# Joining the second half of one mixture-of-experts stage, a norm and linear attention into one stage that works on token rows, batch by batch

**Profile.** The page is one execution under the profiler, slowest core; times in us unless marked ns, Lnnn a source line. Parts: engine busy times, 40 slices in busy tenths (PEclk is TensorE's granted clock), DMA queues, the critical chain, the costliest instruction groups (busy, mean ns, idle before and its releaser), DMA issues. The chain is left out here.

```text
span 1016.5 us, 15552 instructions
## 1 busy us (share of the span) xinstructions
PE 773.2 (76%) x5586; PEld 697.1 (69%) x5586; DVE 571.3 (56%) x1277; ACT 429.9 (42%) x795; POOL 310.0 (30%) x240
## 2 busy tenths in 40 slices
PE   0850899799699998746269999952148898699997
PEld 0640888798698898635169999951118797488774
DVE  2512555446635545441859999933365536477876
ACT  1462444443535324165046666611057362444430
POOL 2304111112111112132068888737654000300111
PEclk9975899899899999865579999985578999699999
DMA  5213111102010110077013232213210000200000
GB/s 143 78 54 88 23 27 43 23 2 46 23 24 24 46 23 1 2 218 244 0 53 95 84 89 89 78 52 84 80 52 1 1 1 2 83 16 16 20 22 19
DMA packets 46850, 52.55 MB, mean 52 GB/s; under 512 B 12122, under 2 KB 37184, under 8 KB 46648
## 3 DMA queue, kind: packets, MB, share of 16 engines
q1 hardware_dynamic: 38836, 39.40, 13.4%
q0 software_dynamic: 4960, 11.07, 4.1%
q10 hardware_dynamic: 2980, 1.10, 0.5%
HBM read 40.27 MB, written 11.13 MB: 51 GB/s over the span
## 5 line engine op out<-in xcount | busy, mean ns | idle before, releaser
L73 PE MATMUL front_pj<-front_x_hi,front_w_lo 128*128 128x330 f32 (+1 forms) x320 | 100.5, 314 | 12.4 <-DVE front_value L807 10.7
L74 PE MATMUL front_pj<-front_x_lo,front_w_hi 128*128 128x330 f32 (+1 forms) x320 | 96.9, 303 | 0.0
L75 PE MATMUL front_pj<-front_x_hi,front_w_hi 128*128 128x330 f32 (+1 forms) x320 | 96.8, 302 | 0.0
L1458 POOL DMA_INDIRECT ffn_arena<-y_dram,ffn_gate_source x50 | 67.6, 1352 | 42.9 <-DVE ffn_gate_source L1350 31.2
L73 PEld LDWEIGHTS front_pj<-front_x_hi,front_w_lo 128*128 128x128 f32 x320 | 63.7, 199 | 16.0 <-DVE front_value L807 12.6
L587 POOL TENSOR_TENSOR front_scratch<-front_query_t,h 128x1100 f32<-128x1100 f32 x16 | 40.4, 2528 | 108.8 <-PE front_att L1116 108.8
L1466 POOL TENSOR_TENSOR ffn_w_lo<-ffn_raw,ffn_w_hi 128x1024 fp32r<-128x1024 f32 x25 | 59.9, 2395 | 24.9 <-ACT ffn_w_hi L1540 13.2
L2260 DVE SCALAR_TENSOR_TENSOR ffn_acc<-ffn_ob,ffn_gate_cw,ffn_acc 128x256 f32<-128x256 f32 (+1 forms) x126 | 60.9, 483 | 10.8 <-PE ffn_ob L75 7.0
L74 PEld LDWEIGHTS front_pj<-front_x_lo,front_w_hi 128*128 128x128 f32 x320 | 63.5, 198 | 0.2
L579 POOL TENSOR_TENSOR front_value_dec<-front_value,front_scratch 110x512 f32<-110x512 f32 x16 | 17.0, 1060 | 151.8 <-PE front_ts L1100 124.3
L75 PEld LDWEIGHTS front_pj<-front_x_hi,front_w_hi 128*128 128x128 f32 x320 | 63.2, 198 | 0.0
(11 more groups left out here) (336 smaller groups left out, 2308.6 us busy)
## 6 DMA issues: line engine op xcount, KB each, us to landing
h<-decay_rows_dram SPq DMA_DIRECT2D x16, 550.0 KB, 4.9
ffn_raw<-in_L_ffn_W SPq DMA_DIRECT2D x16, 512.0 KB, 8.2
places_dram<-ffn_arena SPq DMA_DIRECT2D x25, 256.0 KB, 2.1
y_dram<-ffn_arena SPq DMA_DIRECT2D x4, 550.0 KB
ffn_raw<-in_L_ffn_expert_w SPq DMA_DIRECT2D x8, 256.0 KB, 5.0
out<-ffn_out SPq DMA_DIRECT2D x14, 128.0 KB
rows<-in_txt SPq DMA_DIRECT2D x4, 330.0 KB
front_value<-in_L_attn_Wq SPq DMA_DIRECT2D x4, 256.0 KB, 3.9
```

The lines of the kernel that those rows point to most:

```text
L73: nc.tensor.matmul(out, w_lo, x_hi, start=first, stop=False)
L74: nc.tensor.matmul(out, w_hi, x_lo, start=False, stop=False)
L75: return nc.tensor.matmul(out, w_hi, x_hi, start=False, stop=last)
L1458: nc.gpsimd.indirect_dma_start(out=xg[i % NX][:, o], out_offset=None, in_=m.y_dram, in_offset=bass.IndirectOffsetOnAxis(ap=router.source[: ...
```

**Starting point.**

| | us |
|---|---|
| median of 3 runs | 1016.18 |
| profiled execution, its own time | 1018.27 |
| span of its profile | 1016.5 |
| TensorE (PE) busy | 773.2 (76%) |
| VectorE (DVE) busy | 571.3 (56%) |
| ScalarE (ACT) busy | 429.9 (42%) |
| GpSimd (POOL) busy | 310.0 (30%) |

**Task.**

```python
# layer 0, end: each token adds its two weighted experts
h = h + y + sum_k weight[k] * expert_out[place[k]]
# layer 1, linear attention, 16 heads of 16
x = layernorm(h)
q = elu(x @ Wq + bq) + 1
k = elu(x @ Wk + bk) + 1
v = x @ Wv + bv
kv = einsum("bhsd,bhse->bhde", k, v)
attn = einsum("bhsd,bhde->bhse", q, kv)
h = h + (attn * sigmoid(x @ Wg + bg)) @ Wo + bo
# layer 1, flat experts
x = layernorm(h)
p = softmax(x @ gate_w + gate_b); keep p >= 0.1, renormalised
h = h + sum_e p[e] * (x @ expert_w[e] + expert_b[e])
```

**Patch.**

- The expert stage of layer 0 ends with its last store. `place`, `weight` and `rows` live on into the attention stage.
- The attention stage gathers, adds, and norms on token rows (`bn_stats`, Ln, Exp, one scaled copy), transposes the normed rows, and makes keys and values token-major in one product with 512 columns per tile. Queries and gates stay feature-major. The output product is token-major and is added to `rows`. All of it goes sequence by sequence: while sequence b is projected, sequence b+1 is added and normed.
- The sums go to `y_dram`, a tensor in HBM that layer 0 used before, and the last stage loads its rows from there. Its logits come from the normed and split x.
- The low parts of the attention weights move from GpSimd to VectorE; the class `Norm` goes.

```diff
 stage_hidden_experts, GpSimd, VectorE, ScalarE and TensorE: the end goes
-                for s in two:
-                    pool.wait_ge(ys_stored[s], stored_of(s))
-                pool.wait_ge(router.place_ready, 1)
-                for t in range(T):
-                    if t >= NY:
-                        pool.wait_ge(both_added, t - NY + 1)
-                    for k in range(2):
-                        nc.gpsimd.indirect_dma_start(
...
 stage_linear_attention, orders and banks
+    PJ = turns(0)
+    for b in range(B):
+        PJ += [("kv", t) for t in TILE(b)] + queries(b) + outputs(b - 1) + gates(b) + mixes(b, 0) + turns(b + 1) + mixes(b, 1)
+    PJ += outputs(B - 1)
...
-    NPJ, NTS = 4, 2
+    NPJ, NP = 6, 10
...
 SyncE
+                for b in range(B):
+                    wait_taken(sp, ("o", b * NCH + NCH - 1))
+                    sp.dma_start(m.y_dram[b * SP:(b + 1) * SP].rearrange("(c p) d -> p c d", p=CH), rows[:, b * NCH:(b + 1) * NCH]).then_inc(stored, 16)
+                sp.wait_ge(stored, 16 * B)
...
 GpSimd
+                def gather(b):
+                    for t in TILE(b):
+                        if t >= NP:
+                            pool.wait_ge(both_added, t - NP + 1)
+                        for k in two:
+                            nc.gpsimd.indirect_dma_start(
...
+                gather(0)
...
+                gather(1)
+                for b in range(B):
+                    add_bias(b)
+                    if b + 2 < B:
+                        gather(b + 2)
...
 ScalarE
+                for kind in MATS:
+                    round_weights(kind)
+                normalise(0)
+                for t in TILE(0):
+                    round_x(t)
+                act.wait_ge(bias_ready, 1)
+                for b in range(B):
+                    for t in TILE(b):
+                        key_exponential(t)
+                        if t == b * NCH and b > 0:
+                            high_part(b - 1)
+                    for i in range(4):
+                        keep_query(b, i)
+                    if b + 1 < B:
+                        normalise(b + 1)
+                    for use in gates(b):
+                        keep_gate(use)
+                    if b + 1 < B:
+                        for t in TILE(b + 1):
+                            round_x(t)
+                high_part(B - 1)
...
 VectorE
+                for t in TILE(0):
+                    add_first(t)
+                    add_second(t)
+                statistics(0)
+                for n, kind in enumerate(MATS):
+                    dve.wait_ge(rounded, n + 1)
+                    nc.vector.tensor_tensor(w_lo[:, :, AT[kind]], raw[:, :, AT[kind]], w_hi[:, :, AT[kind]].bitcast(F32),
+                                            ALU.subtract).then_inc(split, 1)
+                shifts(0)
+                for t in TILE(0):
+                    split_x(t)
...
+                for b in range(B):
+                    tiles = TILE(b)
+                    for c, t in enumerate(tiles):
+                        keep_kv(t)
+                        if b + 1 < B:
+                            add_first(t + NCH)
+                        if c > 0:
+                            keep_key(t - 1)
+                        if b > 0 and c == 2:
+                            low_part(b - 1)
+                        if b + 1 < B:
+                            add_second(t + NCH)
+                    keep_key(tiles[-1])
+                    if b + 1 < B:
+                        statistics(b + 1)
+                    for i in range(4):
+                        keep_query(b, i)
+                    for _, t in outputs(b - 1):
+                        add_output(t)
+                    if b + 1 < B:
+                        shifts(b + 1)
+                    keep_state(b)
+                    for use in mixes(b, 0):
+                        mix(use)
+                    if b + 1 < B:
+                        for t in TILE(b + 1):
+                            split_x(t)
+                    for use in mixes(b, 1):
+                        mix(use)
+                low_part(B - 1)
+                for _, t in outputs(B - 1):
+                    add_output(t)
...
 TensorE
+                def keys_and_values(t):
+                    b, c = divmod(t, NCH)
+                    bank = take(("kv", t))
+                    if t == 0:
+                        pe.wait_ge(split, 2)
+                    wait_taken(pe, ("x", t))
+                    at = slice(c * CH, (c + 1) * CH)
+                    for kc in range(KC):
+                        last = product(nc, bank[0:CH, :], (x_hi[b % 2][:, kc, at], x_lo[b % 2][:, kc, at]),
+                                       (w_hi[:, kc, 0:KV], w_lo[:, kc, 0:KV]), kc == 0, kc == KC - 1)
+                    last.then_inc(pj_full, 1)
...
 stage_flat_experts
+                def load_rows(g):
+                    whole = [t for t in group(g) if tokens[t] == P]
+                    sp.dma_start(h_rows[:, whole[0]:whole[-1] + 1],
+                                 m.y_dram[whole[0] * P:(whole[-1] + 1) * P].rearrange("(t p) d -> p t d", p=P)).then_inc(rows_loaded[g], 16)
...
-                def turn_rows(g):
...
-                        for kc in range(KC):
-                            nc.tensor.transpose(to[0:n, kc * P:(kc + 1) * P], m.h[:, kc, at], m.ident[:])
...
+                def logits(g):
+                    to = take("logits", g)
+                    pe.wait_ge(gate_ready, 3)
                     for t in group(g):
+                        pe.wait_ge(x_split, t + 1)
                         for kc in range(KC):
+                            x = (x_hi[g % 2][:, t % TG, kc], x_lo[g % 2][:, t % TG, kc])
+                            last = product(nc, to[:, t % TG * E:(t % TG + 1) * E], x, (gate_hi[:, kc], gate_lo[:, kc]), kc == 0, kc == KC - 1)
+                    last.then_inc(logits_full, 1)
```

More of the change, by code:

```diff
@@ L90, in after @@
         eng.wait_ge(sem, value)
[L93 to L261, removed]
-        for i in range(NG):
-            self.add_squares(pool, i)
-        low_part_of_weights()
-        for i in range(len(self.LOW_BY_VECTOR), NG):
-            self.low_part_by_pool(pool, i)
@@ L1360, in stage_hidden_experts @@
     NX = 3
-    NY = 4
     with ExitStack() as ctx:
@@ L1448, in _ @@
                     sp.dma_start(m.places_dram[i * SLOTS:(i + 1) * SLOTS].rearrange("(o p) d -> p o d", p=P), ys[i % 2]).then_inc(ys_stored[i % 2], 16)
+                for s in two:
+                    sp.wait_ge(ys_stored[s], stored_of(s))
             @block.gpsimd
@@ L1750, in stage_linear_attention, with queries, gates, outputs @@
-    ELU = [u for u in PJ if u[0] == "in" and u[2] in "kq"]
-    NPJ, NTS = 4, 2
+    AT = {kind: slice(n * D, (n + 1) * D) for n, kind in enumerate(MATS)}
+    TILE = lambda b: [b * NCH + c for c in range(NCH)]
+    HALVES = [(mc, n) for mc in range(KC) for n in range(NPC)]
+    def queries(b):
+        return [("q", b, mc, n) for mc, n in HALVES]
+    def gates(b):
+        return [("g", b, mc, n) for mc, n in HALVES]
+    def outputs(b):
+        return [("o", t) for t in TILE(b)] if b >= 0 else []
@@ new lines, in turns, with mixes, by_act @@
+    def turns(b):
+        return [("x", t) for t in TILE(b)] if b < B else []
+    def mixes(b, mc):
+        return [("a", b, mc, n) for n in range(NPC)]
+    PJ = turns(0)
+    for b in range(B):
+        PJ += [("kv", t) for t in TILE(b)] + queries(b) + outputs(b - 1) + gates(b) + mixes(b, 0) + turns(b + 1) + mixes(b, 1)
+    PJ += outputs(B - 1)
+    PJ_AT = {use: n for n, use in enumerate(PJ)}
+    def by_act(use):
+        return use[0] in "qg"
+    PJ_COUNT, counts = {}, {True: 0, False: 0}
@@ L1752, in stage_linear_attention @@
+    for use in PJ:
+        counts[by_act(use)] += 1
+        PJ_COUNT[use] = counts[by_act(use)]
     with ExitStack() as ctx:
         sb, ps, sem = open_stage(nc, ctx, "attn1")
-        m.x_hi, m.x_lo = (sb(n, [P, KC, NT], F32R) for n in ("x_hi", "x_lo"))
         two = range(2)
-        raw = sb("raw", [P, 5, KC, D])
-        w_hi = sb("hi", [P, 5, KC, D], F32R)
-        w_lo = sb("lo", [P, 5, KC, D], F32R)
-        bias = sb("bias", [P, 5, KC])
+        rows = m.rows
+        raw = sb("raw", [P, KC, len(MATS) * D])
+        w_hi = sb("hi", [P, KC, len(MATS) * D], F32R)
+        w_lo = sb("lo", [P, KC, len(MATS) * D], F32R)
+        kv_bias = sb("kv_bias", [CH, KV])
+        out_bias = sb("out_bias", [CH, D])
+        bias = sb("bias", [P, 2, KC])
@@ L1769, in stage_linear_attention @@
-        rows = [sb(f"rows{s}", [CH, NCH, 2 * D]) for s in two]
-        kv = [sb(f"kv{s}", [P, KC, P]) for s in two]
-        mixed = [sb(f"mixed{s}", [P, KC, SP]) for s in two]
-        mixed_hi = [sb(f"mixed_hi{s}", [P, KC, SP], F32R) for s in two]
-        mixed_lo = [sb(f"mixed_lo{s}", [P, KC, SP], F32R) for s in two]
+        picked = sb("picked", [CH, NP, 2, D])
+        stats = sb("stats", [CH, T, 6])
```

(242 more changed lines are left out.)

309 lines of the change are left out of this document (71 added, 238 removed).

**After the run.** Faster: a run takes 5.2% less time than it did.

The changed kernel takes 964.32 us (median of 4 runs, 961.95 to 968.77) against 1016.23 us before (median of 4 runs): 51.9 us less, a ratio of 0.9483 with a 95% interval from 0.9461 to 0.9506.

A forecast was written before the change was run, and what follows sets the result against it. It took the gathering stretch as TensorE almost idle, and the attention and last stage as bound by TensorE. Terms: -54 + 10 + 8 - 1.5 = -37.5, so 978 us, between 963 and 996.

The forecast's parts named there:

- gathers and adds beside the products: Attention stage: a quarter of the gathers stay ahead of the first projection; the loop then also adds, norms and splits.
- The first attention product comes 54 us earlier: Last expert store to first product: 6 us landing and barrier, ten gathers in 13, adds through transposes 13; product near 710.
- TensorE stands almost idle: Before the change, last store of expert rows at 678.1 us to first attention projection at 764.5: 86 us.
- The loop grows from 101 to 111 us: Attention loop: 27 us for three sequences, 21 for the last, 3 for slow clock, 6.5 for last output.
- VectorE's share: Attention loop, per sequence: ten adds at 0.48, five biased copies at about 0.69, some thirty others near 0.4, about 23 us.
- Handing over through HBM costs 8 us: Attention to last stage: an added store, and a load behind the barrier, cost about 8 us more.
- The last stage gains 1 to 2 us: Last stage: trades transposes and logits for logits alone, 1 to 2 us less.
- The engines could alternate inside a sequence: Rival, attention loop: VectorE's 23 and ScalarE's 19 us add to 42 a sequence; loop about 170, kernel about 1037; slower 0.04.

**Why the prediction held, and where it was off.**

The main cause is the overlap. With all gathers and adds put ahead of the loop again the kernel took 999.09 us instead of 964.32, so about 35 of the 51.9 us gained, give or take the 2 us between two sessions, are the gathers and adds of three sequences that run while TensorE projects another (in the traces: the first product 39.9 us later, the loop 4.4 shorter). Hiding the norm gives another 4 to 5 us (1004.19 with the norm up front too). The remaining 12 to 14 us stay when only the products overlap. They are above all the transposes and copies of keys and values that went: with that work put back alone the kernel took 976.60 us, 12.3 more. A start that is 6.3 us shorter and a hand-over that is 5.4 longer nearly cancel.

The prediction named 978 us, between 963 and 996, and the measured 964.32 lies at the low edge, inside by 1.3 us where the four executions spread over 6.8. The mechanism, gathers and adds beside the products, was right; that the number is still inside the range is partly luck, since one term was off by nearly 13 us. Term by term, in spans of the profiled executions:

- *The first attention product comes 54 us earlier, since only ten gathers stand ahead of it.* Measured 56.9: from the last store of expert rows to the first product 29.5 us instead of 86.3. The parts were right as well: 4.9 us from the store to the first gather (6 predicted), about 13 for ten gathers, 11.7 from their end to the product (13 predicted). "TensorE stands almost idle" was too strong for the stretch before: it was busy 23.0 of the 86.3 us, and the five slices of the page from about 661 to 788 us read 5, 2, 1, 4 and 8 tenths, not one or two tenths between slices of 9. Of the 56.9 us, 39.9 are the 30 gathers and 10.6 the norm of three sequences, by the runs that put them back up front; the other 6.3 are not overlap.
- *The loop grows from 101 to 111 us, at 27 us per sequence, because norm, gates, transposes and splits follow each other across engines.* This is the step that failed, by a mis-sized term. The loop took 100.0 us (102.6 before, by the same two marks), 22.9 and 22.8 per middle sequence instead of 27. The serial order is there (VectorE waits 2.7 us per sequence for the gates), but TensorE has other products to do in most of that time, and its weight loads waited 2.5 us in two sequences. The pace is close to TensorE's own need, which the prediction had put at 22 us before it took 27: without the gathers and adds of three sequences the middle ones took 21.6, with no such waits. So the order across engines, which the adds delay, costs TensorE about 1.2 us per middle sequence, not 5, and over three sequences the adds, 14.5 us of VectorE's time, cost the loop 4.3. VectorE's share was added up wrongly as well: ten adds at 0.48, five copies at 0.69 and thirty others at 0.4 make 20.3 us, not 23; it was busy 18.8.
- *Handing over through HBM costs 8 us.* Measured 5.3: from the last addition to the first flat expert 20.5 us instead of 15.2. Nearly all of it is the store that the end of the stage waits for.

The timeline of the kernel after, from that store to the statistics of the last stage:

```profile
805.40 0.42 DVE L1827 TENSOR_TENSOR rows<-rows,attn_pj 110x256 f32<-110x256 f32 x1 [0.28 <-PE attn_pj L75]
805.85 0.28 SPq L1645 DMA_DIRECT2D y_dram<-rows  x1
811.35 0.38 SPq L2091 DMA_DIRECT2D ffn_h_rows<-y_dram  x1
...
814.45 1.08 DVE L2204 BATCH_NORM_STATS2 ffn_stats<-ffn_h_rows 128x6 f32<-128x256 f32 x3 [2.97 <-DMA ffn_h_rows<-y_dram]
```

The same place in the kernel before, which had no store there:

```profile
866.58 0.50 DVE L1928 SCALAR_TENSOR_TENSOR h<-attn_pj,attn_bias,h 128x274 f32<-128x274 f32 x1 [0.25 <-PE attn_pj L75]
867.94 0.37 SPq L2095 DMA_DIRECT2D ffn_gate_w<-in_L_ffn_gate_w  x1
```

From the last addition to the next stage's first issue it is 5.5 us, where the kernel before needed 0.9 (867.08 to 867.94). From there to the first flat expert it is 15.0 us against 14.4, so the load of rows and the split logits together cost only 0.6.

- *The last stage gains 1 to 2 us, as transposes and logits become logits alone.* Measured 0.3 (134.2 to 133.9 us). The logits of a group are now 18 short matmuls, which cost about as much as the transposes and shorter logits that they replaced: TensorE was busy 128.5 us in this stage, 128.4 before.
- *The engines could alternate inside a sequence, 42 us each, and the kernel take 1037.* They did not: the middle sequences took 22.9 us with VectorE busy 18.8 and ScalarE 15.9.

The terms give -56.9 - 2.6 + 5.3 - 0.3 = -54.5 us with the loop from 102.6 to 100.0; the other 1.8 us of the span's 56.3 lie ahead of the change, in code that is the same.

**What to carry to other kernels.**

A stretch in which the busiest engine mostly idles is worth nearly its length when the work in it can be cut into pieces that another stage's products cover: only the first piece stays on the path (here 39.9 us of gathers left it and cost the covering loop 4.4). Cost the covered stage by the need of its busiest engine plus a part of what is added to the others (here 4.3 of 14.5 us, 30%), not by the whole chain of waits between them, as long as that engine has independent work queued between the links. A norm or a transpose that looks like a side issue of such a change should be costed for itself: in this kernel about a quarter of the gain was not overlap.

**What the runs showed of the hardware that was not expected.**

A share of 99% busy did not mean that an engine was at its limit. TensorE showed 22.7 busy of 22.9 us per sequence, and with the gathers and adds taken out (4.8 us of VectorE's time per sequence) the same products took 21.6 us, again busy throughout. The waits stood in the rows of its weight loads: 2.5 us in two sequences, and none in the run without the adds.

VectorE and GpSimd stopped each other. The timeline of the kernel after, in the first sequence and just ahead of it:

```profile
710.03 1.12 POOL L1655 DMA_INDIRECT attn_picked<-places_dram,place  x1 [0.30 <-issue]
...
710.79 3.64 DVE L1769 SCALAR_TENSOR_TENSOR rows<-attn_picked,weight,rows 110x256 f32<-110x256 f32 x1
...
711.18 2.96 POOL L1663 TENSOR_TENSOR rows<-rows,attn_out_bias 110x1280 f32<-110x1280 f32 x1
```

```profile
699.18 3.07 DVE L1856 TENSOR_TENSOR attn_lo<-attn_raw,attn_hi 128x512 fp32r<-128x512 f32 x5
...
699.84 3.31 POOL L1655 DMA_INDIRECT attn_picked<-places_dram,place  x1 [0.31 <-issue]
```

An add that takes 0.48 us elsewhere took 3.64 and ended 0.3 us after GpSimd's bias addition; a gather that takes 1.01 us took 3.31 while VectorE split weights, and ended 0.9 us after the last split. The Trainium skill, page "SBUF — State Buffer", section "SBUF: two separate sides", says that the two engines share a pair of ports as an exclusive lock, held for a whole instruction by whichever starts first, and that a VectorE operation with two SBUF inputs takes part in it against a GpSimd operation that reads SBUF. The first row agrees that one engine stops for the other's whole instruction (both VectorE operations have two SBUF inputs, and the bias addition reads SBUF), but by the recorded starts the add was 0.4 us ahead and still waited. For the gather the same section leads one to expect no stop: it infers that this kind of VectorE operation, `tensor_tensor`, does not hold off the issue of a DMA on GpSimd. The 3.31 us differ from that. Nor does a gather hold off the adds: two of them took 0.99 us from 709.28, their usual time, beside the gather from 708.72 to 709.73. In the three later sequences the bias addition began while VectorE waited for the gates, and no VectorE operation beside it shows such a length; those operations read one input from PSUM.

With the row-wise norm of four sequences one behind the other, a sequence took 3.6 us: VectorE's splits of x for the four began at 746.57, 750.21, 753.87 and 757.51 us. The norm of three more sequences cost 10.6 us of that run's start, where 17 had been expected.
